# A four-layer residual block: table moments in closed form, masking on TensorE, work moved between merges, experts and the last projection

**Trace summary.** One profiled execution on the slowest core, in us unless ns is written; L12 is line 12 of the kernel. 1 busy time (PEld: TensorE's weight loads), 2 busy tenths in 40 slices (PEclk: granted clock), 3 DMA queues, 4 the chain that ended last, 5 costly groups with the idle time before them and its releaser, 6 DMA issues. The chain is left out here.

```text
span 933.5 us, 21759 instructions; the slowest of 8 cores (914.0 to 933.5 us)
## 1 busy us (share of the span) xinstructions
PE 811.9 (87%) x8034; PEld 630.7 (68%) x8034; DVE 710.5 (76%) x1560; ACT 589.5 (63%) x1267; POOL 280.4 (30%) x568
## 2 busy tenths in 40 slices
PE   5776895999999998889997989899999988658995
PEld 4363453878888887758886457677777878535775
DVE  5343686999999995756677449799999959576994
ACT  3233576899999993232112348899999943357992
POOL 1700000133444330037400012455555527001650
PEclk9766886899999997989998979899999979978997
DMA  4003033446743310020003557577776420106530
GB/s 126 1 0 54 0 91 91 112 91 143 164 92 82 80 25 1 2 55 1 1 1 101 134 160 221 189 238 238 238 234 218 145 56 1 46 24 184 159 108 12
DMA packets 75818, 91.44 MB, mean 98 GB/s; under 512 B 31620, under 2 KB 53024, under 8 KB 75712
## 3 DMA queue, kind: packets, MB, share of 16 engines
q1 hardware_dynamic: 74672, 89.00, 34.5%
q10 hardware_dynamic: 1040, 1.05, 0.4%
HBM read 79.89 MB, written 9.35 MB: 96 GB/s over the span
## 5 line engine op out<-in xcount | busy, mean ns | idle before, releaser
L1203 DVE CUSTOM_DVE_ANT_0 L2a_prob<-L2a_s_ps,L_bias,NS 128x512 f32<-128x512 f32 (+7 forms) x128 | 101.4, 810 | 15.5 <-POOL L_bias L1283 11.9
L1241 ACT ACTIVATE L2a_prob<-L2a_prob,L2a_ext 128x512 f32<-128x512 f32 (+7 forms) x128 | 98.8, 774 | 14.7 <-DVE L2a_ext L1203 14.7
L1203 DVE CUSTOM_DVE_ANT_0 L0a_prob<-L0a_s_ps,L_bias,NS 128x512 f32<-128x512 f32 (+7 forms) x128 | 101.5, 811 | 5.2 <-PE L0a_s_ps L1140 5.1
L1152 PE MATMUL L0a_t_ps<-ident,L0a_prob 128*128 128x128 f32 x576 | 102.3, 284 | 0.6 <-ACT L0a_prob L1241 0.6
L1152 PE MATMUL L2a_t_ps<-ident,L2a_prob 128*128 128x128 f32 x576 | 102.8, 285 | 0.0
L1241 ACT ACTIVATE L0a_prob<-L0a_prob,L0a_ext 128x512 f32<-128x512 f32 (+7 forms) x128 | 99.0, 775 | 4.2 <-DVE L0a_ext L1203 4.1
L1212 DVE SCALAR_TENSOR_TENSOR L0a_pT_lo<-L0a_t_ps,L0a_pT_hi 128x512 f16<-128x512 f32 x144 | 94.9, 684 | 3.7 <-ACT L0a_pT_hi L1250 3.6
L1212 DVE SCALAR_TENSOR_TENSOR L2a_pT_lo<-L2a_t_ps,L2a_pT_hi 128x512 f16<-128x512 f32 x144 | 94.7, 684 | 2.8 <-ACT L2a_pT_hi L1250 2.6
L1250 ACT ACTIVATE L0a_pT_hi<-L0a_t_ps 128x512 f16<-128x512 f32 x144 | 82.5, 590 | 3.4 <-PE L0a_t_ps L1152 2.2
L1250 ACT ACTIVATE L2a_pT_hi<-L2a_t_ps 128x512 f16<-128x512 f32 x144 | 81.8, 587 | 3.5 <-PE L2a_t_ps L1152 2.7
L1168 PE MATMUL L2a_o_ps<-V,L2a_pT_hi 128*128 128x64 f16 x576 | 66.6, 194 | 8.7 <-DVE L2a_pT_lo L1212 7.7
(11 more groups left out here) (465 smaller groups left out, 2429.3 us busy)
## 6 DMA issues: line engine op xcount, KB each, us to landing
L_bias<-table SPq DMA_DIRECT2D x32, 512.0 KB, 5.0
L_bias<-in_fside_16xSxS SPq DMA_DIRECT2D x16, 512.0 KB, 6.0
L_first_q<-qT SPq DMA_DIRECT2D x28, 256.0 KB, 3.2
L_bias<-in_fside_16xSxS SPq DMA_DIRECT2D x16, 448.0 KB, 5.2
L_bias<-in_fside_16xSxS SPq DMA_DIRECT2D x16, 384.0 KB, 7.2
qT<-O SPq DMA_DIRECT2D x10, 512.0 KB, 3.8
L_bias<-in_fside_16xSxS SPq DMA_DIRECT2D x16, 320.0 KB, 4.0
L_bias<-in_fside_16xSxS SPq DMA_DIRECT2D x16, 256.0 KB, 4.0
```

Of the source, the lines that this page charges most:

```text
L1152: last = pe.transpose(t_ps[bank][:, j * P:(j + 1) * P], prob[u % 2][:, i * P:(i + 1) * P], ident[:, :])
L1203: v.tensor_tensor_reduce(out=prob[par][:, at:at + n], in0=score_tile(p), in1=src, scale=unscale, scalar=NS[:, u, r:r + 1], op0=ALU.add, op ...
L1241: a.activation(prob[par][:, at:at + n], prob[par][:, at:at + n], ACT.Exp, bias=ext[par][:, r:r + 1], scale=-1.0, accum_out=rsum[u % 3][:, ...
```

**Old kernel.**

| | before |
|---|---|
| time, median of 3 runs (lowest to highest) | 942.62 us (930.21 to 998.94) |
| profiled execution: time, span of its slowest core | 935.3 us, 933.5 us |
| TensorE (PE) busy | 811.9 us, 87% |
| VectorE (DVE) busy | 710.5 us, 76% |
| ScalarE (ACT) busy | 589.5 us, 63% |
| GpSimd (POOL) busy | 280.4 us, 30% |
| spans of the eight cores | 914.0 to 933.5 us |

**Task.**

```python
def bias_of(n, w0, b0, g0, w1, b1, g1, w2, b2):          # L0 and L3: bias by distance
    pos = arange(-n + 1, n)[:, None]
    h = silu(ln(pos @ w0 + b0, g0))                      # ln: mean and variance over 256, eps 1e-5
    h = silu(ln(h @ w1 + b1, g1))
    h = h @ w2 + b2
    return transpose(h[i[:, None] - i[None, :] + n - 1], (2, 0, 1))

def attention(x, bias):                                  # 16 heads of 64, one key and value for all
    xn = ln(x, g_in); q = xn @ Wq; k, v = split(xn @ Wkv)
    k, v = concat(null_key, k), concat(null_value, v)    # L0, L3: q and k are l2-normalised
    sim = q @ k.T * scale + concat(null_bias, bias)
    sim = where(causal, neg, sim); sim = where(key_mask, sim, neg)
    return ln(softmax(sim) @ v @ Wout, g_out)

def experts(x, cond):                                    # 8 experts of width 128, best 2, and 2 shared
    scores = softmax((x @ wt.T + cond @ wg.T) / 2)
    y = sum over the best 2 of weight * ((leaky(x @ w_gate[e]) * (x @ w_up[e])) @ w_down[e])
    return y + leaky(x @ sw_gate) * (x @ sw_up) @ sw_down

x = x + attention(x, bias_of(L0))                        # x: (2, 1024, 256)
x = x + experts(x, cond)                                 # L1
x = x + attention(x, fside)                              # L2: bias given, (16, 1024, 1024)
x = x + attention(x, bias_of(L3))                        # L3
```

**Patch.** Tables: the first layer's rows are an affine function of the distance, so their variance follows from three means (of w·w, w·b and b·b) per layer; the squares of that layer and their products go. The scale is spread by products with a diagonal matrix, and the second layer runs in two halves of 512 columns. L2: the mask on the diagonal tile is one more product in the score's sum; GpSimd's pass over the bias goes and VectorE waits for each bias row's own transfer. Merges: the one of L0 also turns and splits x and splits the experts' weights; the one of L2 also picks the own rows of L3 and takes their statistics. Experts: the first expert's products come before the router's. L3: a projection of its own, which takes the two query tiles first.

```diff
@@ bias_tables
+            for l in range(NL):
+                for n, pair in enumerate(((W0, W0), (W0, B0), (B0, B0))):
+                    last = v.tensor_tensor(squares[:, l, n, :], weights_of(l, pair[0]), weights_of(l, pair[1]), ALU.mult)
...
+            ww, wb, bb = (moments[:, :].rearrange("p (l n) -> p l n", n=3)[:, :, n] for n in range(3))
...
+                v.scalar_tensor_tensor(out=spot_var[l][:, :], in0=place[l][:, :], scalar=top[:, l:l + 1], in1=place[l][:, :],
+                                       op0=ALU.mult, op1=ALU.mult).then_inc(spots_made, 1)
...
+                for c in range(NC):
+                    per = Q // NC
+                    v.tensor_tensor(rows[l][:, halves[c]].rearrange("p (q n) -> p q n", n=P), repeat(ident[:, :], per),
+                                    spread(std[l][:, c * per:(c + 1) * per], P), ALU.mult).then_inc(rows_made, 1)
...
+            def first_root_of(l):
+                a.wait_ge(spots_made, l + 1)
+                a.activation(std[l][:, :], spot_var[l][:, :], ACT.Sqrt, bias=rest[:, l:l + 1]).then_inc(std_made, 1)
...
-                for q in range(S // P):
-                    last = pe.matmul(var_ps[l][:, at(q, P)], std[l][:, q:q + 1].to_broadcast([P, P]), ident[:, :], start=True, stop=True)
+                for c in range(NC):
+                    pe.wait_ge(rows_made, n * NC + c + 1)
+                    wait(pe, normed, (n - 1) * NC + c + 1)
+                    pe.matmul(scale_ps[:, halves[c]], part_ones[:, :], rows[l][:, halves[c]], start=True, stop=True).then_inc(scale_spread, 1)
...
-            for l in range(NL):
-                variance(l)
-            for l in range(NL):
-                spread_scale(l)
-            for l in range(NL):
-                product(l)
-            for l in range(NL):
-                variance(NL + l)
-            for l in range(NL):
-                spread_scale(NL + l)
+            pe.matmul(var_ps[0][:, 0:NL * 3 * KD], part_mean[:, :], squares[:, :, :, :].rearrange("p l n k -> p (l n k)"),
+                      start=True, stop=True).then_inc(moments_made, 1)
+            spread_scale(0)
+            product(0, 0)
+            spread_scale(1)
+            product(0, 1)
+            product(1, 0)
+            variance(0, 0)
+            product(1, 1)
+            variance(0, 1)
+            variance(1, 0)
+            spread_scale(2)
+            variance(1, 1)
+            spread_scale(3)
@@ attend
                     pe.matmul(out[:, c:c + w], q1[b][:, r * P:(r + 1) * P],
                               K1[:, keys + c:keys + c + w], start=True, stop=False)
+                    if not cosine and c + w == n:
+                        pe.matmul(out[:, n - P:n], keep["ident_mask"][:, :], keep["later16"][:, :], start=False, stop=False)
                     last = pe.matmul(out[:, c:c + w], q2[b][:, r * P:(r + 1) * P],
                                      K2[:, keys + c:keys + c + w], start=False, stop=True)
...
-                elif not cosine:
-                    wait(v, bias_masked[buf], u // 2 * RQ + p + 1)
+                if not cosine:
+                    wait(v, bias_in[buf][p], (u // 2 + 1) * 16)
...
-                    pool.affine_select(out=tile, in_=tile, compare_op=ALU.is_ge, fill=masked, base=0,
-                                       pattern=[[-1, P]], channel_multiplier=1).then_inc(bias_masked[buf], 1)
@@ merge
+            def pick_own(t):
...
+                wait(pe, added, t + 1)
+                half, n = divmod(t, NT // OT)
+                pick = keep["own_pick"][:, P - part - n * part:2 * P - part - n * part]
+                last = pe.matmul(own_ps[:, half, 0:D], pick, X[:, t, :], start=n == 0, stop=n == NT // OT - 1)
...
+            def turn_x(t):
+                wait(pe, added, t + 1)
+                wait(pe, x_split, t - 1)
+                for k in range(KD):
+                    last = pe.transpose(x_ps[:, t % 2, k * P:(k + 1) * P], X[:, t, k * P:(k + 1) * P], ident[:, :])
+                last.then_inc(x_turned, 1)
...
-            pipelined(pe, tiles, [(turn, 1), (products, 0)])
+            pipelined(pe, tiles, [(turn, 1), (products, 0)] + ([(turn_x, -2)] if experts_follow is not None else [])
+                      + ([(pick_own, -2)] if own_follows else []))
...
+                pipelined(a, tiles, [(take, 1), (root, -1), (high_of_weights, 0), (high_of_x, -2)])
...
+                pipelined(v, tiles, [(variance, -1), (take, 1), (norm, -1), (low_of_x, -3)])
@@ experts
-            for t in range(NT):
-                wait(pe, x_split, t - 3)
-                for k in range(KD):
-                    last = pe.transpose(x_bank(t)[:, k * P:(k + 1) * P], X[:, t, k * P:(k + 1) * P], ident[:, :])
-                last.then_inc(turned, 1)
...
             for m in range(MT):
                 up(0, m)
                 if m == 0:
...
+                    logits()
+                if m == RANKED:
+                    turn_logits()
@@ project_own (new; TensorE's order, norms, values and stores as in project)
+    seq = list(range(NT, tiles)) + list(range(NT))
...
+            for i in range(4):
+                turn_x(i)
+            pe.wait_ge(prepared, 1)
+            products(0)
+            for i in range(4, tiles):
+                turn_x(i)
+                keys_and_values(i - 4)
+            for t in range(tiles - 4, NT):
+                keys_and_values(t)
+            products(1)
+            pe.wait_ge(k_lo, 1)
...
+            turn_q(0)
...
+            turn_q(1)
```

More of the change, by code:

```diff
@@ L255, in bias_tables @@
     centered = sb("centered", [P, NL * NV, KD])
+    squares = sb("squares", [P, NL, 3, KD])
+    moments = sb("moments", [P, NL * 3])
+    top = sb("top", [P, NL])
+    near = sb("near", [P, NL])
+    rest = sb("rest", [P, NL])
     w1s = [sb(f"w1s{l}", [P, KD, D]) for l in range(NL)]
@@ L326, in _ @@
+            last.then_inc(squares_made, 1)
+            v.wait_ge(places_in, 32)
             v.wait_ge(dist_made, 1)
-            v.wait_ge(places_in, 32)
             for l in range(NL):
-                last = v.tensor_scalar(dist[l][:, :], dist_i[:, :], shift_sb[:, l:l + 1], None, ALU.add)
-            link(last)
[L332 to L335, removed]
@@ new lines, in _ @@
+            v.wait_ge(moments_made, 1)
+            link(v.tensor_reduce(moments[:, :], var_ps[0][:, 0:NL * 3 * KD].rearrange("p (n k) -> p n k", k=KD), AX_X, ALU.add))
+            ww, wb, bb = (moments[:, :].rearrange("p (l n) -> p l n", n=3)[:, :, n] for n in range(3))
+            link(v.tensor_scalar(top[:, :], ww, 1e-30, None, ALU.max))
+            link(v.reciprocal(near[:, :], top[:, :]))
+            link(v.tensor_tensor(near[:, :], wb, near[:, :], ALU.mult))
+            link(v.tensor_tensor(rest[:, :], wb, near[:, :], ALU.mult))
@@ new lines, in _ @@
+            link(v.tensor_tensor(rest[:, :], bb, rest[:, :], ALU.subtract))
+            link(v.tensor_scalar(rest[:, :], rest[:, :], 0.0, EPS, ALU.max, ALU.add))
+            for l in range(NL):
+                last = v.tensor_scalar(place[l][:, :], place[l][:, :], near[:, l:l + 1], None, ALU.add)
+            link(last)
+            for l in range(NL):
+                v.scalar_tensor_tensor(out=spot_var[l][:, :], in0=place[l][:, :], scalar=top[:, l:l + 1], in1=place[l][:, :],
+                                       op0=ALU.mult, op1=ALU.mult).then_inc(spots_made, 1)
@@ L394, in _ @@
                 v.bn_stats(keep["stat"][:, t, :], keep["X"][:, t, :])
[L395 to L399, removed]
-            for l in range(NL):
-                invert(NL + l)
-            for l in range(NL):
[L403 to L409, removed]
+            second(0, 1)
+            add_squares(0, 0)
+            second(1, 0)
+            add_squares(0, 1)
+            second(1, 1)
+            add_squares(1, 0)
+            invert(2)
+            add_squares(1, 1)
+            norm(2)
+            invert(3)
+            norm(3)
+            for l in range(NL):
+                for c in range(NC):
+                    v.wait_ge(b_product, l * NC + c + 1)
+                    v.tensor_scalar(table[l][:, PAST[l] + halves[c].start:PAST[l] + halves[c].stop], bias_ps[l][:, halves[c]],
+                                    b2c[l][:, :], -COSINE_Q * COSINE_K, ALU.add, ALU.mult).then_inc(tab, 1)
+                v.wait_ge(tab, l * (NC + 1) + NC)
                 v.tensor_tensor(table[l][:, PAST[l]:PAST[l] + OWN], table[l][:, PAST[l]:PAST[l] + OWN], future_sb[:, l, :], ALU.add).then_inc(tab, 1)
@@ L437, in _, with variance @@
             a.dma_start(keep["X"][:, 0:NT, :], x_tiles).then_inc(x_in, 16)
[L438 to L442, removed]
+            for l in range(NL):
+                first_root_of(l)
+            silu(0)
+            silu(1)
+            square(0, 0)
+            square(0, 1)
+            square(1, 0)
+            second_root_of(0)
+            square(1, 1)
+            second_root_of(1)
+            silu(2)
+            silu(3)
         @block.tensor
         def _(pe):
```

(125 more changed lines are left out.)

538 lines of the change are left out of this document (391 added, 147 removed).

**After the run.** The edit saved 3.3% of the run time.

| | before | after |
|---|---|---|
| time, median of 10 runs each (lowest to highest) | 940.75 us (930.21 to 998.94) | 906.82 us (903.69 to 918.06) |
| profiled execution: time, span of its slowest core | 935.3 us, 933.5 us | 904.32 us, 902.5 us |
| spans of the eight cores | 914.0 to 933.5 us | 891.1 to 902.5 us |

The ratio is 0.9669, with an interval of 0.9629 to 0.9709: about 31 us less; 905 us had been forecast. A gain in us that goes with a ratio is its share of 937.8 us, the median of the kernel before by the same rule.

The account below looks back on a forecast made before the run. The prediction took the kernel as a row of stages with barriers, each stage's saving reaching the end. It summed 18 + 5 + 2 + 8 = 33 us off 935.3, near 903, and predicted 905 us, range 888 to 924.

Parts of the forecast that it names:

- The tables, forecast 18 us: Bias tables: closed-form variances and halves that let VectorE, ScalarE and TensorE overlap were to take 18 us off the 82.6.
- The experts, forecast 8 us back for 3 in the first merge: Experts' opening of 15.0 us: 8 taken back, against about 3 for two transposes of x per tile in the merge; net 5.
- The mask, forecast net 2: Second attention: VectorE's 9.4 us wait for GpSimd's mask goes, 128 TensorE products at 0.06 us cost 7.7; net 2 us.
- The rival of 950 us: Mask products and picks cost 0.19 us each (24 us), tables keep the lower clock: 942 becomes 950; slower given 0.02.
- The last projection, forecast 12 off and 4 for the picking: Last projection: query tiles taken first hide behind the key chain, 12 us less; picking own rows costs second merge about 4; net 8.

**Why the prediction came near, and where its steps missed.**

The main cause of the measured outcome is the bias tables. With the new tables alone the kernel's time was 0.971 of the one before, some 27 us less; with the whole change it is 0.9669, some 31 us less (medians 913.25 us against 937.94, and 906.82 against 940.75).

**The tables, forecast 18 us: the right stage and mechanism, and an effect behind it that was not in the sum.** The stage was rightly read as a chain of hand-overs. Its median fell from 77.6 to 63.2 us, and on core 1, from which 18 was forecast, from 82.7 to 64.9. That the 18 came out on core 1 is in part luck: cores 0 and 1 stood at a lower granted clock there and needed some 6 us more for the tables than cores 2 and 3. Two parts shorten the stage. The closed form of the first layer's variance alone brought it to 71.2 us; the two halves alone, with the squares and variance products left in, to 65.5. So the larger part is overlap. The first norm shows the smaller one: before, it started at 23.00 us, behind the products that spread the scale, which had to wait for the variance products; now the root comes from three means per layer and the norm starts at 12.62. Core 1 before, then after (start, us, engine, line):

```profile
23.00 4.48 DVE L379 TENSOR_TENSOR tables_x<-tables_x,tables_var_ps 128x2048 f32<-128x2048 f32 x2 [3.12 <-PE tables_var_ps L459]
```

```profile
7.80 0.49 ACT L473 ACTIVATE tables_std<-tables_spot_var,tables_rest 128x8 f32<-128x8 f32 x2 [5.57 <-DVE tables_spot_var L376]
12.62 1.22 DVE L424 TENSOR_TENSOR tables_x<-tables_x,tables_scale_ps 128x1024 f32<-128x1024 f32 x1
```

VectorE is busier now (43.20 us of 64.20 on core 5; 34.00 of 79.50 before): the stage got shorter because the engines overlap. What the forecast did not have: before, in 20 of 23 runs, two neighbouring cores stood at 0.81 of TensorE's clock or below from the tables into the first attention. Those runs had a median of 937.7 us, the three without took 925.75 to 930.05. With the new tables alone no run of three showed it, with the whole change 3 of 11. That is about 10 us beyond the stage: without such a pair of cores the kernel before took 927.2 us, with the new tables alone 911.9, which is 15 us less and near the stage's 17. It is shown that this goes with the tables; what decides whether it comes is not.

**The experts, forecast 8 us back for 3 in the first merge: the 8 nearly came, the 3 was mis-sized, and a cost behind it was missing.** The way to the first gate fell from 13.9 to 6.8 us on the median core, 7.1 less. But the merge, which now turns and splits x and splits the weights, grew by 6.8 and not by 3, and the rest of the experts' stage by 3.6, which the sum did not have. The forecast charged the merge for TensorE's transposes alone. VectorE's work there grew by 7 us, on core 5 before, then after:

```profile
346.00:382.90 36.90, 31.98 (x256) 31.33 (x257) 26.04 (x57) 11.39 (x17) 0.01 (x1) 0.96 0.00 1
```

```profile
330.60:374.20 43.60, 34.80 (x272) 33.03 (x272) 33.39 (x65) 20.04 (x35) 13.05 (x10) 0.93 0.00 1
```

(The columns are stretch, us, busy time of TensorE, its weight loads, VectorE, ScalarE and GpSimd, granted clock, DMA share, GB/s.) About 3 us of the 7 are the splitting of x, 8 operations of 0.42 us. The other 5 are the merge's own scaling and residual add on VectorE, which take longer while GpSimd splits weights: 0.42 us each without it, 0.67 to 1.41 with it. In the merge's last four tiles VectorE is now busy for 15.28 of 16.20 us and TensorE for 13.57; before, it was TensorE, with 14.43 of 14.70 us (VectorE 12.85). That this is what lengthens the merge is read from the trace and not isolated by a run.

Behind the first gate, the router's products now stand between the first and the second expert, with the ranking after them, and the next gates come later. On core 5 after, ScalarE's first two gates are 5.75 us apart (before, at 396.64 and 400.22, 3.58), and a step of the ranking waits for VectorE:

```profile
381.02 0.60 ACT L2026 ACTIVATE L_gate_act<-L_pg 128x512 f32<-128x512 f32 x1 [8.04 <-PE L_pu L1954]
386.77 0.60 ACT L2026 ACTIVATE L_gate_act<-L_pg 128x512 f32<-128x512 f32 x1 [5.14 <-PE L_pu L1954]
393.05 0.26 ACT L2032 ACTIVATE L_work<-L_work 128x64 f32<-128x64 f32 x1 [4.38 <-DVE L_work L2058]
...
413.69 0.60 ACT L2026 ACTIVATE L_gate_act<-L_pg 128x512 f32<-128x512 f32 x1 [2.12 <-PE L_pu L1954]
```

```profile
396.64 0.60 ACT L1625 ACTIVATE L_gate_act<-L_pg 128x512 f32<-128x512 f32 x1 [8.39 <-PE L_pu L1534]
400.22 0.60 ACT L1625 ACTIVATE L_gate_act<-L_pg 128x512 f32<-128x512 f32 x1 [2.46 <-PE L_pu L1534]
...
425.39 0.60 ACT L1625 ACTIVATE L_gate_act<-L_pg 128x512 f32<-128x512 f32 x1 [2.20 <-PE L_pu L1534]
```

From the first gate to the tenth it takes 32.7 us (413.69), before 28.8 (425.39). With this part alone the kernel took 937.52 us against 937.94, a ratio of 0.9983 (0.995 to 1.0015).

**The mask, forecast net 2: mis-sized, 6 in the stage and 9 in the time.** The forecast set VectorE's wait for the mask, 9.4 us, against the 128 added products at 0.06 us each, charged in full because TensorE looked full. Over the whole stage that wait was 11.9 us on core 1; the 9.4 leave out its first 2.5. The price was right: in the trace after, 0.055 to 0.056 us pass in most cases from a mask product (L1505 below) to the next product, some 7 us in all. Charging it was wrong. On core 5 TensorE was busy for 191.12 us of the second attention's 204.7 before and for 190.27 of 196.2 after, with 126 more records: the added products fit into time in which it had waited.

```profile
600.27 0.22 PE L1502 MATMUL L2a_s_ps<-K,L_first_q 128*128 128x128 f16 x1
600.33 0.22 PE L1505 MATMUL L2a_s_ps<-later,ident_mask 128*128 128x128 f16 x1
600.38 0.22 PE L1506 MATMUL L2a_s_ps<-K,L_first_q 128*128 128x128 f16 x1
```

VectorE, with 188.90 of 196.20 us busy (188.72 of 204.7 before), has almost no time left in this stage, and its wait for the mask is gone (VectorE's waits of over 4 us on core 5, before, then after: us in total, times, longest):

```profile
DVE L2a_prob L1203 <- POOL L_bias L1283: 11.0, 11, 2.6
```

```profile
DVE L2a_prob L1567 <- PE L2a_s_ps L1506: 4.1, 3, 2.7
```

With the mask alone the stage took 196.2 us and the kernel's ratio was 0.9904 (931.15 us against 937.94). The rival of 950 us, with 0.19 us for each added product and the tables kept at the low clock, is refuted: the products cost 0.056, and the tables fell by 14 us although their granted clock on core 5 stayed where it was (0.87 before, 0.86 after).

**The last projection, forecast 12 off and 4 for the picking: the 12 was mis-sized, because only half of the overlap came.** The second merge grew by 3.0, near the 4. The projection fell by 4.3. The query tiles were to hide behind the keys. The second one does: its products, 3.60 us, run while the keys are normed. The first one does not: in TensorE's order its products, 5.22 us on core 5, stand ahead of the products of all eight key tiles. On core 5 the keys' last copy ends 24.2 us after the stage's start at 770.0; before, it ended 22.6 us after 786.9, although the picking still stood ahead of the keys. Without the picking the first turn of a tile comes 1.9 us after the start in place of 6.5. By these two figures I estimate that 4.6 of the 5.6 us that core 5 gains in this stage (41.7 to 36.1) are the picking that left, and about 1 us the new order. Core 5 before, then after, TensorE and ScalarE:

```profile
793.36 0.60 PE L904 MATMUL L3p_x_ps<-ident,L3p_xn 128*128 128x128 f32 x4
...
808.48 1.02 ACT L817 ACTIVATE K<-L3p_tr_ps 128x1024 f16<-128x1024 f16 x1 [0.45 <-PE L3p_tr_ps L928]
```

```profile
771.86 2.34 PE L1300 MATMUL L3p_x_ps<-ident,L3p_xn 128*128 128x128 f32 x8 [3.53 <-DVE L3p_xn L1127]
774.00 5.22 PE L1319 MATMUL L3p_q_ps<-Wq,L3p_xT 128*128 128x512 f32 x8
...
785.68 3.60 PE L1319 MATMUL L3p_q_ps<-Wq,L3p_xT 128*128 128x512 f32 x8
...
793.21 1.02 ACT L1285 ACTIVATE K<-L3p_tr_ps 128x1024 f16<-128x1024 f16 x1 [0.66 <-PE L3p_tr_ps L1344]
```

With this part alone the two stages changed by +3.2 and -4.9, and the kernel's ratio was 0.9924 (932.88 us against 937.94).

**The sum.** 905 was forecast (the terms, 33 us off a run of 935.3, make 902) and 906.82 measured, but not from the terms as written, and that the sum came so near is luck. In the stages of the median core the tables gave 14 of 18, the first merge and the experts together lost 3 where 5 were to be gained, the last projection and the picking gave 1 of 8, and the mask gave 6 for 2. The vanished low clock gave about 10, which no term had. The parts alone (tables 0.971, mask 0.9904, last projection with picking 0.9924, experts with the first merge 0.9983) multiply to 0.953 where 0.9669 was measured together: they do not add. Why the mask and the last projection gained more alone than their stages gave is open; their intervals are wide (5 to 13 us and 3 to 12 us).

**What to carry to other kernels.**

Before work is moved out of an opening, price it in its new place on every engine that it touches, and see whether what stays behind only lands behind the next hand-over. Here the opening lost 7 us and the merge grew by as much, since the forecast had priced TensorE alone. An engine that is busy for over 90% of a stage need not be its limit: TensorE was at 93% in the second attention and took 126 more products without getting busier, while VectorE's wait for the mask set the pace. And compare the cores of one execution before summing stages: the slowest one here was 13.7 us behind the median for a reason that showed in the column of the granted clock.

**What the runs showed of the hardware that was not expected.**

Two neighbouring cores (0 and 1, or 2 and 3, 4 and 5, 6 and 7) can stand at 0.81 of TensorE's clock, with stretches at 0.50 between, for over 100 us, while the other two of their die do not: in the first projection (100 to 120 us) core 1 of the kernel before shows 0.81, cores 2 and 6 of the same execution 1.00. 0.81 lies between the two levels (0.50 and 1.00). A core in such a pair (both neighbours with a mean clock under 0.926 in the run) took 932.4 us on average before, the others 921.4, and the run as a whole about 10 us more. The Trainium skill, TensorE: Matmul & The Clock Gate, in the section Seeing it yourself, tells of a peak-current limiter that takes a whole die to 13/16 of the clock (81.2%). The level agrees with the 0.81 here; the extent does not, since the cores of the die's other pair stood at 1.00, and the measurement decides.

Where it begins and ends is alike in every trace that has it, 14 cores of five executions. All five kernels (the one before and four with parts of the change) run the second layer's products of the tables in one unbroken run of 7.3 to 7.7 us, and the 0.81 begins 4.4 to 6.3 us into the first of these; it is last seen 159 to 161 us later, with TensorE as busy as before. In the kernel before, the first run starts at 27.56 us on core 1; with the closed form alone it starts at 21.84 us, and the 0.81 begins 6 us earlier too. Core 1 of the kernel before, around the beginning and the end (columns as in the merge's rows above):

```profile
27.60:32.10 4.50, 4.50 (x11) 2.11 (x12) 2.50 (x8) 2.11 (x2) 3.93 (x8) 1.00 0.00 0
32.30:35.20 2.90, 2.90 (x6) 0.89 (x4) 0.00 (x0) 0.00 (x0) 2.90 (x2) 0.81 0.00 0
...
163.60:191.00 27.40, 27.40 (x335) 22.39 (x334) 25.10 (x54) 24.23 (x54) 4.28 (x8) 0.81 0.50 112
192.00:200.00 8.00, 8.00 (x116) 6.44 (x115) 7.91 (x19) 7.71 (x20) 4.04 (x7) 1.00 0.32 70
```

Why one pair shows it and another does not, with the same program on all eight cores, is open. So is what happens in the runs of the whole change that had a pair, as none of them was profiled.

Some of VectorE's operations took longer while GpSimd was at work in the first merge after the change. Over all eight cores, the scaling by g_out and the residual add took 0.42 to 0.43 us in the 56 cases in which GpSimd was not splitting weights, and 0.67 to 1.41 us in the 72 in which it was. The step that reads a product's result (L0m_y from L0m_y_ps) took 0.54 us in both. Core 5, with and without GpSimd at work:

```profile
365.56 2.67 POOL L1722 TENSOR_TENSOR expert_w_lo<-expert_raw,expert_w_hi 128x512 fp32r<-128x512 f32 x2 [2.56 <-ACT expert_w_hi L1798]
365.77 1.34 DVE L1842 TENSOR_TENSOR L0m_yg<-L0m_y,g_out 128x256 f32<-128x256 f32 x1
...
370.54 0.42 DVE L1842 TENSOR_TENSOR L0m_yg<-L0m_y,g_out 128x256 f32<-128x256 f32 x1
```
